# GpSimd divides the last batch's attention outputs, batch 3's chain goes ahead of the others' routing, and half the softmax coefficients move to GpSimd

## What was changed

- `last_batch` on VectorE goes; GpSimd does the same multiplications and the sum for batch 3, the first (`weighted(B - 1, 0)`) in the last group, the other two after it. All of them work on the rows in use alone.
- For batches 0 to 2 the coefficients are multiplied on GpSimd (`signed`) behind VectorE's reciprocal, and the reciprocal stands two maxima later in its group.
- TensorE: `rows_t` of batch 1 moves into the last group; batch 3's late features and both projections come ahead of `rows_t(2)`, `logits(2)` and `back`. VectorE runs the `late` steps earlier, and ScalarE's `modulate(2)` comes last of its three.
- `places` is split: its 16 x 128 comparison is now `positions`, and the small part of half 0 stands ahead of the last norm line.
- Counts and banks of TensorE's filler matmuls (`constants`) and the banks of `back` change.
- The two weighted products of batch 2 on GpSimd stand one group apart from before: the first goes behind the first mask of its group.

```diff
@@ -134,7 +134,7 @@
 
 
 
-    ROWS_T, BACK = ((2, 2, 2, 2), (2, 5, 6, 4)), ((3, 3, 3, 2), (2, 5, 6, 4))
+    ROWS_T, BACK = ((2, 2, 2, 2), (2, 4, 6, 5)), ((3, 3, 3, 2), (2, 4, 6, 5))
     LOGITS = ((1, 1, 7, 7), (7, 7, 3, 3))
     RANKS, SLOTS = ((4, 5), (7, 0)), (6, 1)
 
@@ -241,6 +241,9 @@
         ch.link(nc.vector.tensor_copy(self.pos[:, :, t], self.pos_f[:, :, t]))
         ch.step(nc.vector.tensor_scalar(self.slot[:, 0, :, t], self.pos[:, :, t], 7, None, ALU.logical_shift_right))
         ch.link(nc.vector.tensor_scalar(self.slot[:, 1, :, t], self.pos[:, :, t], P - 1, None, ALU.bitwise_and))
+
+    def positions(self, ve, ch, half):
+        nc, t, K = self.nc, slice(half * HALF, (half + 1) * HALF), self.K
         numbers = self.sb["table"][:, 16:16 + P]
         for k in range(K):
             ch.step(nc.vector.tensor_tensor(self.in_place[:, k, t], numbers.unsqueeze(1).to_broadcast([P, HALF, P]),
@@ -1506,15 +1512,23 @@
                 nc.gpsimd.affine_select(out=block_p, in_=block_p, pattern=[[0, JH], [1, P]], compare_op=ALU.is_ge, fill=0.0,
                                         base=0, channel_multiplier=-1).then_inc(masked, 1)
 
+            def signed(b):
+
+                gp.wait_ge(inverted, b + 1)
+                nc.gpsimd.tensor_scalar(r_b[:], r_b[:], coef_p[:], None, ALU.mult).then_inc(r_ready, 1)
+
             def weighted(b, n):
 
                 gp.wait_ge(o_in, 32 * (b + 1))
                 gp.wait_ge(r_in, 32 * (b + 1))
-                nc.gpsimd.tensor_tensor(o_b[b % 2][:, n, :], o_b[b % 2][:, n, :], r_w[b % 2][:, n, :], ALU.mult).then_inc(n_mul, 1)
+                rows = slice(0, 2 * HD * heads(b))
+                nc.gpsimd.tensor_tensor(o_b[b % 2][rows, n, :], o_b[b % 2][rows, n, :], r_w[b % 2][rows, n, :], ALU.mult
+                                        ).then_inc(n_mul, 1)
 
             def difference(b):
                 gp.wait_ge(n_mul, 2 * (b + 1))
-                nc.gpsimd.tensor_tensor(at[b], o_b[b % 2][:, 0, :], o_b[b % 2][:, 1, :], ALU.add).then_inc(at_ready, 1)
+                rows = slice(0, 2 * HD * heads(b))
+                nc.gpsimd.tensor_tensor(at[b][rows], o_b[b % 2][rows, 0, :], o_b[b % 2][rows, 1, :], ALU.add).then_inc(at_ready, 1)
 
             def rows_back(b, which):
 
@@ -1552,29 +1566,36 @@
             lowest(2)
             split_maxima(1)
             for g in range(GROUPS):
-                if g == GROUPS - 1:
-                    router.norm.deviations(gp, 0)
                 causal(g, 0)
+                if g == GROUPS - 3:
+                    weighted(B - 2, 0)
                 if g == GROUPS - 1:
                     router.norm.deviations(gp, 1)
+                    weighted(B - 1, 0)
                 if g + 2 < GROUPS:
                     cut_out(g + 2)
                     split_maxima(g + 2)
                 for kb in range(1, NQ):
                     causal(g, kb)
+                    if g == GROUPS - 2 and kb == 2:
+                        router.norm.deviations(gp, 0)
                 if g == 1:
                     lowest(B - 1)
                 if g == 2:
                     gp.wait_ge(w_in, 2 * 16)
                     for b in range(B):
                         nc.gpsimd.tensor_tensor(wproj_b[:, b, :], wproj[:], gates[:, b, 1, 0, :], ALU.mult).then_inc(wproj_ready, 1)
+                if g >= KVH and g % KVH == NORM_AT:
+                    signed(g // KVH - 1)
                 if g >= KVH:
                     b = g // KVH - 1
                     n = g % KVH - NORM_AT - (2 if b == B - 2 else 3)
-                    if 0 <= n < 2:
+                    if n == 1 or (n == 0 and b < B - 2):
                         weighted(b, n)
                     if n == 1:
                         difference(b)
+            weighted(B - 1, 1)
+            difference(B - 1)
             router.norm.deviations(gp, 2)
             router.norm.deviations(gp, 3)
             experts_gpsimd(gp)
@@ -1685,8 +1706,12 @@
                 if b >= 1:
                     ve.wait_ge(r_out, 16 * b)
                 count = heads(b)
-                ch.link(nc.vector.reciprocal(r_b[:, 0:count], l_b[b % 2][:, 0:count]))
-                nc.vector.tensor_scalar(r_b[:, 0:count], r_b[:, 0:count], coef_p[:], None, ALU.mult).then_inc(r_ready, 1)
+                inverse = nc.vector.reciprocal(r_b[:, 0:count], l_b[b % 2][:, 0:count])
+                if b < B - 1:
+                    inverse.then_inc(inverted, 1)
+                else:
+                    ch.link(inverse)
+                    nc.vector.tensor_scalar(r_b[:, 0:count], r_b[:, 0:count], coef_p[:], None, ALU.mult).then_inc(r_ready, 1)
 
             def late(n):
 
@@ -1699,17 +1724,6 @@
                                                 ALU.mult))
                 pair = late_w[:, n].rearrange("p i (h a) d -> p i h a d", a=2)
                 nc.vector.tensor_tensor(late_a[:, :, n], pair[:, :, :, 0, :], pair[:, :, :, 1, :], ALU.add).then_inc(late_ready, 1)
-
-            def last_batch():
-
-                b, rows = B - 1, slice(0, 2 * HD * heads(B - 1))
-                ve.wait_ge(o_in, 32 * (b + 1))
-                ve.wait_ge(r_in, 32 * (b + 1))
-                for n in range(2):
-                    ch.step(nc.vector.tensor_tensor(o_b[b % 2][rows, n, :], o_b[b % 2][rows, n, :], r_w[b % 2][rows, n, :], ALU.mult))
-                ch.wait()
-                ve.wait_ge(at_ready, B - 1)
-                nc.vector.tensor_tensor(at[b][rows, :], o_b[b % 2][rows, 0, :], o_b[b % 2][rows, 1, :], ALU.add).then_inc(at_ready, 1)
 
             first_rows()
             lambda_sums()
@@ -1754,12 +1768,12 @@
                 router.norm.variances(ch, b)
 
             for g in range(GROUPS):
-                if g >= KVH and g % KVH == NORM_AT:
-                    factors(g // KVH - 1)
                 for ahead in range(2 if g == 0 else LEAD, LEAD + 1):
                     for a in range(NA):
                         if g + ahead < GROUPS:
                             maximum(g + ahead, a)
+                        if a == 1 and g >= KVH and g % KVH == NORM_AT:
+                            factors(g // KVH - 1)
             ve.wait_ge(coef_ready, JH)
             rows_copied(0)
             rows_copied(1)
@@ -1768,21 +1782,22 @@
             residual(0)
             rows_copied(2)
             residual(1)
+            late(1)
             router.early_rows(ve, 0)
             residual(2)
-            late(1)
             router.early_rows(ve, 1)
-            last_batch()
             late(2)
-            router.early_rows(ve, 2)
             late(3)
             router.choose(ve, ch, 0)
+            router.early_rows(ve, 2)
             residual(3)
+            router.places(ve, ch, 0)
             router.norm.lines(ve, B - 1)
             router.shared_tail(ve)
-            router.places(ve, ch, 0)
+            router.positions(ve, ch, 0)
             router.choose(ve, ch, 1)
             router.places(ve, ch, 1)
+            router.positions(ve, ch, 1)
             router.bases(ve, ch)
             router.one_hots(ve, ch)
             router.experts_of(ve, ch)
@@ -1886,11 +1901,11 @@
             router.modulate(ac, 0)
             copy_outputs(GROUPS - 1)
             router.modulate(ac, 1)
-            router.modulate(ac, 2)
             ac.wait_ge(late_at_mm, 1)
             last = B - 1
             nc.scalar.copy(at[last][2 * HD * heads(last):P, :], PS[2 * HD * heads(last):P, 3, :]).then_inc(late_copied, 1)
             copy_rows(last)
+            router.modulate(ac, 2)
             for b in range(B - 1):
                 router.rows_back(ac, b)
             router.normalise(ac, B - 1)
@@ -2125,32 +2140,37 @@
                 rows(7, 8)
                 if g >= GROUPS - 3:
                     late_transposed(g - (GROUPS - 3))
+                if g == GROUPS - 1:
+                    pe.wait_ge(exp_done, NE * GROUPS - 1)
+                    router.rows_t(pe, 1)
 
             for kb in range(1, NQ):
                 values(GROUPS - 1, kb)
-            router.rows_t(pe, 1)
-            router.rows_t(pe, 2)
+            constants(6, 1)
             late_transposed(3)
             router.logits(pe, 0)
+            router.logits(pe, 1)
             late_features()
-            router.logits(pe, 1)
+            constants(6, 1)
             first_projection(3)
+            constants(6, 1)
+            second_projection(3)
+            router.ranks(pe, 0)
+            router.rows_t(pe, 2)
             router.back(pe, 0)
-            second_projection(3)
+            router.back(pe, 1)
             router.logits(pe, 2)
-            router.back(pe, 1)
             router.back(pe, 2)
-            router.ranks(pe, 0)
-            constants(4, 5)
+            constants(5, 4)
             router.rows_t(pe, 3)
             router.logits(pe, 3)
             router.back(pe, 3)
             pe.wait_ge(router.h_ready, 2)
-            constants(5, 5)
+            constants(4, 6)
             router.ranks(pe, 1)
```

(5 more changed lines are left out.)

## The computation

```python
# x: (4, 512, 128); NQ, NKV, HD = 16, 8, 8
scores = jnp.where(causal, jnp.einsum('bhqd,bhkd->bhqk', q, k) / math.sqrt(HD), -jnp.inf)
aw = jax.nn.softmax(scores, axis=-1).reshape(Bx, NQ, 2, Sx, Sx)
aw = aw[:, :, 0] - lam * aw[:, :, 1]
attn = jnp.einsum('bhqk,bhkd->bhqd', aw, v) * (1.0 - LAMBDA_INIT)
...
y = attn @ Wproj
y = jnp.transpose(y, (0, 2, 1)).reshape(Bx, Sx, Hx)
x = x + ga * (y @ Wproj)
h = _layernorm(x, axis=-1) * (1 + cb) + sb
probs = softmax(h @ gate_w.T)
top_w, top_i = jax.lax.top_k(probs, 2)
...
for e in range(8):
    out = out + (silu(h @ w1[e].T) * (h @ w3[e].T)) @ w2[e].T * gates[:, e:e + 1]
x = x + gb * out
```

## Where the time went without the edit

| what | value |
|---|---|
| time, median of 3 (lowest to highest) | 597.56 us (595.37 to 598.63) |
| the profiled execution's own time | 598.44 us |
| its span in the profile | 596.7 us |
| mean granted clock of TensorE, share of full | 0.939 |
| TensorE busy | 515.9 us (86%) |
| VectorE busy | 429.4 us (72%) |
| ScalarE busy | 328.9 us (55%) |
| GpSimd busy | 311.7 us (52%) |
| the chain that ended last, by engine | TensorE 73%, VectorE 15%, DMA 4%, ScalarE 3%, GpSimd 2% |

### Profiler output for the unedited kernel

The page is one execution under the profiler, slowest core; times in us unless marked ns, Lnnn a source line. Parts: engine busy times, 40 slices in busy tenths (PEclk is TensorE's granted clock), DMA queues, the critical chain, the costliest instruction groups (busy, mean ns, idle before and its releaser), DMA issues.

```text
span 596.7 us, 12939 instructions
## 1 busy us (share of the span) xinstructions
PE 515.9 (86%) x3948; PEld 364.4 (61%) x3948; DVE 429.4 (72%) x1668; ACT 328.9 (55%) x544; POOL 311.7 (52%) x472
## 2 busy tenths in 40 slices
PE   4978559967589999999999999998797899999960
PEld 2657459955256444544444544445486799999960
DVE  4785746636859899999999999994859445455436
ACT  4744326622573577777777777775620444454523
POOL 3541055417634586665685667566500577677630
PEclk9998759988699899999999999999969899999995
DMA  8400112322672546557635543431930111111215
GB/s 326 203 2 19 53 37 72 70 75 56 125 133 56 105 99 132 128 108 173 161 80 123 136 120 88 86 80 38 331 102 19 37 49 50 49 48 50 45 33 206
DMA packets 90496, 58.20 MB, mean 98 GB/s; under 512 B 72673, under 2 KB 76770, under 8 KB 88614
## 3 DMA queue, kind: packets, MB, share of 16 engines
q1 hardware_dynamic: 81550, 41.18, 27.4%
q0 software_dynamic: 3744, 7.68, 5.1%
q10 hardware_dynamic: 5136, 8.52, 4.1%
HBM read 37.72 MB, written 19.63 MB: 96 GB/s over the span
## 4 chain that ended last, share of the span: by engine, by line
PE 73%; DVE 15%; DMA 4%; ACT 3%; issue 3%; POOL 2%; ACTq 0%; SPq 0%; POOLq 0%; DVEq 0%
PE banks L1140 15%; PE banks L1984 13%; PE banks L1972 11%; PE banks L1958 11%; PE banks L1153 9%; DVE banks L1675 3%; PE banks L1924 1%; PE banks L1127 1%; PE banks L760 1%; PE banks L363 1%; DVE r_in_place L246 1%; DMA f_hg<-scratch_h_rows,r_source 1%; PE banks L810 1%; PE banks L2065 1%; DMA a_at<-scratch_back_rows,home 1%
## 5 line engine op out<-in xcount | busy, mean ns | idle before, releaser
L1675 DVE CUSTOM_DVE_ANT_1 banks<-banks,a_mask 128x480 f32<-128x480 f32 (+14 forms) x480 | 189.8, 456 | 15.0 <-PE banks L1958 13.2
L1830 ACT ACTIVATE a_prob_<-banks 128x1024 f32<-128x1024 f32 x160 | 154.4, 1021 | 52.6 <-PE banks L1972 52.6
L1506 POOL TENSOR_SCALAR_AFFINE_SELECT a_prob_<-a_prob_ 128x512 f32<-128x512 f32 x128 | 82.1, 645 | 72.6 <-ACT a_prob_ L1830 72.6
L1958 PE MATMUL banks<-a_k_u_,a_q_u_ 72*128 72x512 bf16 (+15 forms) x512 | 103.1, 291 | 4.2 <-DVE a_neg_max_ L1675 4.2
L1958 PEld LDWEIGHTS banks<-a_k_u_,a_q_u_ 72*128 72x128 bf16 x512 | 64.8, 148 | 67.1 <-DVE a_neg_max_ L1675 34.7
L1140 PE MATMUL banks<-f_hgt,f_w_now 128*112 128x128 f32 (+1 forms) x808 | 100.4, 276 | 0.0
L1972 PE MATMUL banks<-a_q_u_,a_k_x_ 75*128 75x512 bf16 x320 | 97.3, 386 | 0.4 <-ACT a_prob_ L1830 0.4
L1140 PEld LDWEIGHTS banks<-f_hgt,f_w_now 128*112 128x112 f32 (+1 forms) x808 | 94.9, 183 | 0.0
L951 POOL DMA_INDIRECT f_hg<-scratch_h_rows,r_source x62 | 59.7, 963 | 61.7 <-DVE r_source L296 32.7
L1984 PE MATMUL banks<-a_prob_,a_v_g_ 128*32 128x512 f32 (+3 forms) x1024 | 83.7, 445 | 2.5 <-POOL a_prob_ L1506 2.5
L1675 DVE DVE_READ_ACCUMULATOR2_ANT a_neg_max_<- 128x1 f32 x512 | 71.1, 140 | 0.0
(11 more groups left out here) (244 smaller groups left out, 690.5 us busy)
## 6 DMA issues: line engine op xcount, KB each, us to landing
a_q_u_<-scratch_q_parts SPq DMA_DIRECT2D x15, 576.0 KB
scratch_o_rows<-a_o_sb_ ACTq DMA_DIRECT2D x28, 256.0 KB, 2.3
w<-in_w SPq DMA_DIRECT2D x2, 2048.0 KB, 10.7
w<-in_w SPq DMA_DIRECT2D x2, 1792.0 KB, 11.5
scratch_q_parts<-a_part_ SPq DMA_DIRECT2D x24, 128.0 KB
a_k_u_<-scratch_k_parts SPq DMA_DIRECT2D x48, 48.0 KB
f_back<-scratch_back_rows SPq DMA_DIRECT2D x4, 512.0 KB, 4.9
w<-in_w SPq DMA_DIRECT2D x2, 896.0 KB, 18.9
```

Source lines behind the costliest of these rows:

```text
L1506: nc.gpsimd.affine_select(out=block_p, in_=block_p, pattern=[[0, JH], [1, P]], compare_op=ALU.is_ge, fill=0.0, base=0, channel_multiplier= ...
L1675: last = nc.vector.tensor_tensor_reduce(out=found, in0=found, in1=mask[:, :, TG - 4 * (t + 1):], scale=-1.0, scalar=-MASKED, op0=ALU.add, ...
L1830: nc.scalar.activation(prob[g % 2][:, 2 * e:2 * e + 2].rearrange("p s j t c -> p (s j) t c"), PS[:, b0:b0 + 2, :].rearrange("p s (j c t) - ...
L1958: last = nc.tensor.matmul(PS[:, a % 3, off:off + width], queries[:, g % 2, :, t], k_u[r][:, :, g % 2 * TG:g % 2 * TG + 4 * (t + 1)], start ...
```

## Measured

The kernel now needs 1.1% less time.

| | before | after |
|---|---|---|
| time, median (lowest to highest), 12 runs each | 599.23 us (594.65 to 605.44) | 592.11 us (588.93 to 595.39) |
| ratio after to before, 95% interval | | 0.9885 (0.9854 to 0.9916) |
| span of the profiled execution | 596.7 us | 592.0 us |
| VectorE busy | 429.4 us | 424.4 us |
| GpSimd busy | 311.7 us | 316.4 us |

By that ratio the change makes the kernel faster by 1.15%, or 6.9 us (5.0 to 8.7).

The account below looks back on a forecast made before the run. It took one chain at the attention's end, through VectorE and TensorE to batch 3's residual, as the bound. Clock held: 1.5 + 0.5 + 3.5 + 1 = 6.5 us, less 1 us, so 5.5 us: 592.0 us, range 589.0 to 596.0.

Parts of the forecast that it names:

- two small ones, one on each side: About 0.5 us gained by moving the small part of the placing; 1 us lost to new waits on GpSimd.
- The loop: Attention loop: 0.88 us less coefficients on VectorE per batch, at most 2.6 us; counted 1 us, TensorE being mostly longer.
- The clock: Attention's end: filling TensorE's gap keeps the full clock, chain 3.5 to 4 us shorter; two chances in three, 2.5 expected.
- The order: Attention's end: VectorE's work, batch 2's transposes and a VectorE step leave the chain to batch 3's residual; 1.5 to 2 us.
- taking 2.2 us of VectorE out of it: Attention's end: batch 3's product and sum leave the chain, with GpSimd doing them beside it; part of the 1.5 to 2 us.
- The split of the placing: Attention's end: the small part of the placing moves into the wait for GpSimd's power; about 0.5 us gained.
- New waits on GpSimd: Deduction from the summed gain for waits that the change adds on GpSimd; 1 us lost.
- The strongest way to a loss: Batch 3's factors land late, GpSimd holds back the last masks, TensorE idles and drops its clock earlier; 601 us.

Follow-up runs that it names:

- The three parts run alone: Each against the kernel before: coefficients and reciprocal's place only, 596.40 us; batch 2's first product behind the mask only, 596.77 us; change without its attention-loop parts, 595.78 us.

## Looking back

### Why the prediction was right

**Outcome.** The kernel went from 599.23 to 592.11 us, a ratio of 0.9885 (0.9854 to 0.9916); 592.0 us had been forecast. The mechanism in the tail, order and clock, was right. That the two times agree to 0.1 us is luck: the forecast took 5.5 us off 597.56 us, the median of the three runs then at hand, and the gain was 6.9 us from 599.23 us, the median of twelve. Errors of the terms also cancelled: the loop's was far too small, two small ones, one on each side, were nothing, and the clock was counted in full.

**The main cause** is in two parts of similar size. (1) In the attention loop, waits of TensorE on VectorE and GpSimd are gone: 226.5 us became 221.6 us in the profiled executions. (2) In the tail, batch 3's chain no longer queues behind batch 2's transposes and VectorE, and TensorE stays longer at its full clock: the stretch from the last copy of the attention's outputs to the first gather for the experts went from 35.65 to 30.00 us.

**The loop, forecast at 1 us, is 4.0 to 4.8 us, summed from its three pieces.** This step failed. The argument was that TensorE is the longer engine in most of the loop, so a shorter VectorE gives little. On the mean that is so; but each of the three groups that held a batch's factors took 8.10 us where its neighbours took 7.06. With only the coefficients moved to GpSimd and the reciprocal two maxima later, all three fell to 7.12 us and the loop lost 2.94 us (the kernel 0.4%, ratio 0.9962). With the coefficients alone, the reciprocal in its old place, they took 7.2 us. So VectorE's 0.88 us product was on the path in full. Most of these 0.88 us was, as far as the traces tell, a wait for GpSimd's operation beside it (last section), so another place for the product might have done as well as another engine; no run tried that. A second piece, 0.6 to 1.4 us, wasn't in the forecast at all: batch 2's first product waited 1.81 us on GpSimd for a DMA and held back a mask that TensorE needed. I had read the chain, which named ScalarE's exponential as what released the mask; it had ended 20 ns before the mask started, but the mask also stood behind GpSimd's product. With only that product moved behind the mask the group took 7.56 us and not 8.97, though the whole time (ratio 0.9990, 0.9959 to 1.0022) can't show so little. A third, 0.43 us, is a wait of TensorE that is gone since VectorE's late step of the last group but two goes ahead of batch 0's rows; that it comes from this alone is read from the trace.

**The clock, forecast at 3.5 us with two chances in three, is 3.9 us where it had fallen for 10.2 us.** The mechanism was right. In the profile before, TensorE was nearly idle for a microsecond behind the last group, then worked 10.2 us at the lower of its two levels (1.2 GHz, granted clock 0.50), and a first projection took 2.06 us and not 1.16. With three filler matmuls in a wait there and nothing else changed, the clock stayed at 1.00 over the projections, the second choice of experts started 16.75 us after the last copy and not 20.65, and the kernel was 0.5% faster (ratio 0.9950, 0.9918 to 0.9982). The whole tail gained less, 35.65 to 32.58 us, because the clock then fell for 3.4 us behind the second choice, where it cost 0.8 to 1.0 us. The Trainium skill, "TensorE: Matmul & The Clock Gate", part 1, says that a gate sets one of these two levels by how busy the array has been; the traces agree, with granted clocks of 1.00 and 0.50 on the two sides of each fall. But the fall is not fixed by the order. In the old order without fillers, five profiled executions spent 10.2, 10.2, 10.2, 6.8 and 3.4 us at the lower level between the last copy and the second choice; in the new one four of seven spent none, and three 3.4 us. Two in three was about right, but the sum took the whole 3.5 us: on the mean the clock gave some 2.7 us (the tail's mean gain of 4.2 less 1.5 for the order).

**The order, forecast at 1.5 to 2 us, is 1.4 to 1.6 us.** It is read from the last copy to the second choice of experts, between kernels with as much time at the lower level in that stretch. With 3.4 us each it took 17.88 us in the old order and 16.45 in the new; with none, 16.75 (three fillers in) and 15.16. Over the whole tail the same pairs differ by 1.7 us (33.00 and 31.30) and 2.6 us (32.58 and 30.00), but there the old-order kernels had further falls of the clock ahead of the first gather, and the new ones none. By the chains of waits, what gives it is that batch 2's rows and transposes leave the chain. The forecast also gave credit for taking 2.2 us of VectorE out of it: put back on VectorE, with all else as after, that work cost 0.4 us in the trace, and the time was that of after (592.21 us).

**The split of the placing, forecast at 0.5 us, is nothing.** At equal clock the second choice of experts came 16.45 us after the last copy with the split and without. VectorE waits for the logits there (0.73 us with the split, none without), so work taken off VectorE only lengthens its wait.

**New waits on GpSimd, forecast at 1 us, did not come.** The strongest way to a loss, batch 3's factors landing late beside the expert weights, neither: GpSimd's first product of batch 3 ran at 423.10 without a wait for them. GpSimd needs 1.27 us for each of batch 3's products, which VectorE does in 0.64 (1.28 for two). The Trainium skill, "GPSIMD Engine Reference", section 3.1, has 4497 against 2293 ns for a larger one, a ratio of 1.96; the trace agrees, with 2.0. Off the chain it doesn't matter.

**What doesn't add up by one trace.** The two profiled executions differ by 10.6 us in these two stages and by 4.7 us in all. The start of the kernel, whose instructions are the same, was 5.4 us later in the profile after: its mean granted clock from 60 to 92 us was 0.52, not 0.68. Over twelve executions with an unchanged first layer the loop began between 202.1 and 207.7 us, at 202.1 to 206.0 in the old tail order and 202.8 to 207.7 in the new. And behind the first gather the new order takes 132.6 to 133.8 us against 132.1 to 132.6, 0.9 us more on the mean. That goes with the place of a fall of the clock. In the new order 3.4 us at the lower level (6.8 in the three executions that also fell in the tail) lie over the experts' first tiles (0.78 at 465 to 470 us after, 0.94 before). The one old-order execution with a fall there, 3.9 us behind its first gather, took 132.60 us, as the new ones with 3.4 us (132.64 to 132.93); one with no fall near the gather took 132.19. Taking means over the profiled executions, the tail gains 4.2 us (34.84 in five of the old order without fillers, 30.62 in seven of the new), the loop 4.5 (four with the old loop, six with the new), and the end gives back 0.9; that is 7.8 us, within the measured 6.9 (5.0 to 8.7). The three parts run alone gave 2.3, 0.6 and 2.2 us, 5.1 together, each give or take 1.9; so their sum can't be told from 6.9.

**Open.** What sets the moment at which the clock falls in a given execution wasn't settled. Nor were the changed filler counts ahead of the experts put back alone; as far as the one old-order execution with a fall there shows, the place of the fall accounts for the 0.5 us at the experts' start without them.

### What to carry to other kernels

Don't judge a change in a loop by the mean busy shares: compare the length of the group that holds the work with its neighbours; here the difference, 8.10 against 7.06 us, was what moving the work gave. Where an in-order engine runs an operation that waits for a DMA ahead of one that the bottleneck needs, swap them; the sign of it here was an operation with no idle time in front that the chain put down to another engine's end 20 ns earlier. Before a short chain of matmuls, look at the granted clock: filling the wait in front with filler matmuls can pay, but count them to fit the wait, because here the time with ten couldn't be told from that without (ratio 0.9987; tail 34.20 us), while three gave 0.5% (0.9950; 32.58 us). Fillers in the first layer's router took the kernel on from a ratio of 0.9885 to 0.9789. And look at the clock of the whole stretch before two kernels are compared by it: a fall of 3.4 us at another place moved the tail by 0.8 us or more.

### What the runs showed of the hardware that was not expected

The same instruction stream gets its low-clock stretches at different places in different executions. Up to 92 us the first layer's program is the same in twelve profiled kernels, and its mean granted clock from 60 to 92 us was 0.68 in six of them, 0.63 in five and 0.52 in one.

GpSimd's product of 512 columns on 64 partitions took 1.27 to 1.29 us, that on 128 partitions 1.26 to 1.29: half the partitions saved nothing.

VectorE's product with the coefficients waits for a GpSimd operation beside it. For the last batch (128x64 elements) it took 1.01 us before, and between 0.31 and 1.36 us over the fourteen profiled kernels. Each time it ended 0.05 us after the GpSimd sum that ran beside it, however late it had started. The longest and the shortest, the kernel with only batch 2's first product moved, and then the one with batch 3's products back on VectorE:

```profile
411.30 1.36 DVE L1691 TENSOR_SCALAR a_r_b<-a_r_b,a_coef_p 128x64 f32<-128x64 f32 x1
411.34 1.27 POOL L1517 TENSOR_TENSOR a_at<-a_o_b_ 128x512 f32<-128x512 f32 x1
```

```profile
408.46 1.27 POOL L1531 TENSOR_TENSOR a_at<-a_o_b_ 128x512 f32<-128x512 f32 x1
409.47 0.31 DVE L1711 TENSOR_SCALAR a_r_b<-a_r_b,a_coef_p 128x64 f32<-128x64 f32 x1
```

So its own work is 0.31 us at most. The product of batches 0 to 2 (128x128, 0.88 us) had a GpSimd operation of 1.10 us beside it all 18 times that the profiles hold it, and ended 0.08 us after that one; by the same pattern most of its 0.88 us is a wait. GpSimd itself does that product in 0.61 us. The Trainium skill, "SBUF — State Buffer", section "Who interferes with whom", speaks of a port pair that the two engines share; these rows fit, but no run took GpSimd away from beside it.
